# Turning quantised rows as 16-bit halves of their words instead of as f32

### What does this kernel compute?

```python
def _dynamic_quant(x, inv_smooth):
    xs = x.astype(jnp.float32) * inv_smooth
    scale = jnp.maximum(jnp.max(jnp.abs(xs), axis=-1, keepdims=True) / QMAX, 1e-08)   # QMAX = 127
    return jnp.clip(jnp.round(xs / scale), -QMAX, QMAX), scale

# x: the output of the LoRA layer, base + SCALING * lora_out, 2048 rows of 512
x_flat = x.reshape(-1, H).astype(jnp.bfloat16)
qg, sg = _dynamic_quant(x_flat, inv_gate)
qu, su = _dynamic_quant(x_flat, inv_up)
gate_out = (qg @ w_gate.T) * sg * s_wgate[None, :]        # 256 columns
up_out = (qu @ w_up.T) * su * s_wup[None, :]
inter = jax.nn.silu(gate_out) * up_out
inter = jnp.clip(inter, -SWIGLU_LIMIT, SWIGLU_LIMIT).astype(jnp.bfloat16)
qi, si = _dynamic_quant(inter, inv_inter)
out = (qi @ w_down.T) * si * s_wdown[None, :]             # 512 columns
```

### Which lines change?

The words that hold a quantised row are read as pairs of 16-bit values; the low half of each word is turned, with a bf16 identity `ident16` that ScalarE makes once in the attention phase. The result lands in PSUM as 16-bit values and is read as 16-bit integers, so a plain copy to fp32r replaces the subtraction of the magic number. The same blocks are turned, in the same order and with the same semaphores.

```diff
--- before.py
+++ after.py
@@ -24,6 +24,7 @@
 I32 = mybir.dt.int32
 U32 = mybir.dt.uint32
 I8 = mybir.dt.int8
+I16 = mybir.dt.int16
 ALU = mybir.AluOpType
 ACT = mybir.ActivationFunctionType
 AX = mybir.AxisListType
@@ -691,7 +692,7 @@
         "s_gate_up": keep["x_in"][:, 1, :].rearrange("p (w c) -> p w c", w=2), "s_down": keep["x_in"][:, 0, :],
         "lang_i": sb("lang_i", [P, TILES], I32), "lang": sb("lang", [P, TILES]), "bias": sb("lang_bias", [P, TILES, EXPERTS]),
         "expert_i": sb("expert_i", [P, EXPERTS], I32), "expert": sb("expert_index", [P, EXPERTS]),
-        "magic": sb("magic", [P, 1]), "minus_magic": sb("minus_magic", [P, 1]),
+        "ident16": sb("ident16", [P, P], BF16), "magic": sb("magic", [P, 1]), "minus_magic": sb("minus_magic", [P, 1]),
     }
 
 
@@ -1103,6 +1104,7 @@
                     nc.scalar.activation(w["lora_b"][:, :], w["lora_b"][:, :], ACT.Copy, scale=LORA_SCALE).then_inc(lora_made, 1)
 
             act.dma_start(w["lang_i"][:, :], io["languages_by_row"]).then_inc(lang_loaded, 16)
+            nc.scalar.activation(w["ident16"][:, :], ident[:, :], ACT.Copy)
 
             def keep_outs(bank):
 
@@ -1445,7 +1447,8 @@
                     else:
                         wait(pe, quant_kept[1], n)
                     for k in range(KT):
-                        ins = nc.tensor.transpose(bank[:, k * P:(k + 1) * P], quant[:, b, which, k * P:(k + 1) * P], ident[:, :])
+                        words = quant[:, b, which, k * P:(k + 1) * P].bitcast(BF16).rearrange("p (c h) -> p c h", h=2)
+                        ins = nc.tensor.transpose(bank.bitcast(BF16)[:, k * P:(k + 1) * P], words[:, :, 0], w["ident16"][:, :])
                     ins.then_inc(done, 1)
                 return turn_one
 
@@ -1473,7 +1476,8 @@
                 else:
                     pe.wait_ge(i_kept, n)
                 for k in range(IT):
-                    ins = nc.tensor.transpose(gate_turned_in[:, k * P:(k + 1) * P], i_quant[:, b, k * P:(k + 1) * P], ident[:, :])
+                    words = i_quant[:, b, k * P:(k + 1) * P].bitcast(BF16).rearrange("p (c h) -> p c h", h=2)
+                    ins = nc.tensor.transpose(gate_turned_in.bitcast(BF16)[:, k * P:(k + 1) * P], words[:, :, 0], w["ident16"][:, :])
                 ins.then_inc(i_turned, 1)
 
             def down(n):
@@ -1536,8 +1540,7 @@
 
                     wait(act, products_done[which], n - 1)
                     act.wait_ge(done, n + 1)
-                    nc.scalar.activation(quant_t[:, b, which, :, :], bank[:, :].rearrange("p (k c) -> p k c", k=KT), ACT.Identity,
-                                         bias=minus_magic[:, 0:1]).then_inc(quant_kept[which], 1)
+                    nc.scalar.activation(quant_t[:, b, which, :, :], bank.bitcast(I16)[:, 0:HID].rearrange("p (k c) -> p k c", k=KT), ACT.Copy).then_inc(quant_kept[which], 1)
                 return keep_one
 
             def round_x(which):
@@ -1561,8 +1564,7 @@
                 act.wait_ge(i_turned, n + 1)
 
                 wait(act, down_done, n - 1)
-                nc.scalar.activation(i_quant_t[:, b, :, :], gate_turned_in[:, 0:INTER].rearrange("p (k c) -> p k c", k=IT), ACT.Identity,
-                                     bias=minus_magic[:, 0:1]).then_inc(i_kept, 1)
+                nc.scalar.activation(i_quant_t[:, b, :, :], gate_turned_in.bitcast(I16)[:, 0:INTER].rearrange("p (k c) -> p k c", k=IT), ACT.Copy).then_inc(i_kept, 1)
 
             in_order([(high_folded, 0), (keep_inter, 4), (round_x(0), 2), (weigh_best, 1), (round_x(1), 2), (keep_quant(0), 2), (keep_hidden, 1), (split_x, 0),
                       (keep_quant(1), 2), (to_bf16, 1), (gate_sigmoid, 2)])
```

### What did one profiled run look like?

How to read it: one execution, slowest core, us unless ns; L and a number is a source line. 1 busy time by engine, 2 the same in 40 slices (tenths; PEclk the granted TensorE clock), 3 DMA queues, 4 the chain that set the end, 5 groups by cost and what they waited for, 6 DMA issues and landing times. The chain is left out here.

```text
span 2024.6 us, 51654 instructions
## 1 busy us (share of the span) xinstructions
PE 1986.4 (98%) x15184; PEld 1816.7 (90%) x15184; DVE 1616.7 (80%) x5063; ACT 1606.0 (79%) x3902; POOL 639.8 (32%) x827
## 2 busy tenths in 40 slices
PE   7999999999998999999999999999999999998998
PEld 6888888888887999999999999999999999998997
DVE  2678777777767988888888888888888888876997
ACT  3278888888878888888888888888888888885554
POOL 0067667667662212212212212212212212220000
PEclk9999999999998999999999999999999999999999
DMA  6744444433357788788788788779789778781111
GB/s 180 193 136 128 120 121 130 125 112 103 105 170 229 257 277 296 258 278 300 251 281 299 254 278 302 261 269 303 255 274 302 262 268 302 263 287 58 43 53 48
DMA packets 344561, 426.61 MB, mean 211 GB/s; under 512 B 31953, under 2 KB 279633, under 8 KB 344466
## 3 DMA queue, kind: packets, MB, share of 16 engines
q1 hardware_dynamic: 307072, 292.95, 45.8%
q0 software_dynamic: 36288, 132.14, 19.2%
q10 hardware_dynamic: 1106, 0.38, 0.1%
HBM read 370.68 MB, written 54.67 MB: 210 GB/s over the span
## 5 line engine op out<-in xcount | busy, mean ns | idle before, releaser
L1192 PE MATMUL outs<-probs_t,v_seq 128*128 128x128 f32 x4096 | 541.0, 275 | 0.0
L984 DVE CUSTOM_DVE_ANT_0 scored<-scores,mask_rows 128x544 f32<-128x544 f32 x512 | 368.4, 720 | 168.7 <-issue 149.5
L1192 PEld LDWEIGHTS outs<-probs_t,v_seq 128*128 128x128 f32 x4096 | 497.6, 192 | 0.1
L1058 ACT ACTIVATE probs<-scored,top 128x544 f32<-128x544 f32 x512 | 388.4, 759 | 2.4 <-DVE top L984 2.3
L1087 ACT ACTIVATE probs_t<-cached_t 128x512 f32<-128x512 f32 x512 | 304.3, 594 | 41.2 <-PE cached_t L1173 39.6
L1069 ACT ACTIVATE k_hi<-k_seq 128x544 fp32r<-128x544 f32 x416 | 275.3, 662 | 42.6 <-PE scores L1159 41.1
L1173 PE MATMUL cached_t<-ident,probs 128*128 128x128 f32 x2048 | 308.3, 273 | 0.6 <-ACT probs_t L1087 0.6
L1003 DVE TENSOR_TENSOR k_lo<-k_seq,k_hi 128x544 fp32r<-128x544 f32 x416 | 294.6, 708 | 9.2 <-ACT k_hi L1069 7.5
L944 POOL COPY rows_now<-value_rows 128x4 uint32 (+1 forms) x63 | 19.7, 312 | 836.5 <-PE outs L1192 836.5
L946 POOL DMA_INDIRECT v_seq<-in_v_cache,rows_now x252 | 252.7, 1003 | 91.3 <-issue 91.0
L1159 PE MATMUL scores<-k_lo,q_hi 128*128 128x288 f32 x832 | 275.3, 331 | 5.4 <-DVE top L984 5.3
(11 more groups left out here) (181 smaller groups left out, 3555.1 us busy)
## 6 DMA issues: line engine op xcount, KB each, us to landing
k_seq<-in_k_turned SPq DMA_DIRECT2D x1024, 128.0 KB, 5.3
q_kept<-x_in SPq DMA_DIRECT2D x128, 256.0 KB, 2.3
q_seq<-q_kept SPq DMA_DIRECT2D x64, 512.0 KB, 6.7
mask_rows<-mask_rows_kept SPq DMA_DIRECT2D x64, 272.0 KB, 4.7
v_seq<-in_w_turned SPq DMA_DIRECT2D x48, 256.0 KB, 3.7
v_kept<-x_in SPq DMA_DIRECT2D x128, 64.0 KB, 2.4
v_seq<-in_wo_turned SPq DMA_DIRECT2D x16, 512.0 KB, 4.0
k_kept<-x_in SPq DMA_DIRECT2D x32, 256.0 KB, 2.3
```

Source lines behind the costliest of these rows:

```text
L984: nc.vector.tensor_tensor_reduce(scored[:, unit % 2, :], scores[:, FIRST:LAST], mask[par][:, :], -SCALE, 3.0e38, ALU.add, ALU.min, top[:, ...
L1058: nc.scalar.activation(probs[:, s, :], scored[:, unit % 2, :], ACT.Exp, bias=top[:, s:s + 1], scale=-1.0, accum_out=total[:, s:s + 1]).the ...
L1192: ins = nc.tensor.matmul(outs[:, i, quad * P:(quad + 1) * P], v_seq[par][:, c, h * D:(h + 1) * D], probs_t[:, unit % 2, c, :], start=(c == ...
```

### How fast was the old version?

| | before |
| --- | --- |
| time, median of three | 2030.49 us |
| profiled execution: its own time, its span | 2026.42 us, 2024.6 us |
| granted TensorE clock, mean | 0.995 of full |
| TensorE busy over the span | 1986.4 us (98%) |
| VectorE busy | 1616.7 us (80%) |
| ScalarE busy | 1606.0 us (79%) |
| GpSimd busy | 639.8 us (32%) |

### Faster or slower?

About level: a run takes 0.17% less time than it did.

The changed kernel took 2027.25 us (median of 21 runs), the kernel before 2030.53 us (median of 21 runs beside them). The ratio is 0.9983, with an interval of 0.9976 to 0.9990: 3.5 us faster by the ratio, 2.0 to 4.9 by its interval. That is under 0.2%. One of the 13 executions of the kernel before that ran beside two of the later kernels took 4029.63 us; it is left out of the ratios, and its cause is open.

A forecast was written before the change was run, and what follows sets the result against it. TensorE was taken to set the second layer's pace, with a tighter loop through ScalarE's copy of the hidden rows. 0.27 and perhaps 0.07 us made 0.34 a tile, 5.4 in 16 tiles: 2030.5 - 5.4 = 2025.1 us, between 2022.0 and 2029.5.

The forecast's parts named there:

- That the kernel would get faster, and where: Second layer, where TensorE sets the pace: 5.4 us less in 16 tiles; chance 0.68 of over 0.2% faster.
- That the up group would gain almost nothing: Up transposes run beside ScalarE's copy of the hidden rows; their 0.18 us turn almost wholly into a longer wait.
- The price of one transpose, by its columns: TensorE, 128 columns in 16 bits: 0.064 us at 0.00044 us a column, against 0.11 in f32, saving 0.045 each.
- The feared slowdown by reading every second half: A 16-bit transpose slows from 0.11 to 0.14 us; ten in 16 tiles add 4.8 us, 2035.3 us; chance of slower 0.05.
- 0.34 us a tile: Gain on TensorE in each second-layer tile: 0.27 us from gate and inner transposes and perhaps 0.07 more.
- a rest from the up group: Perhaps 0.07 us a tile more, beyond the 0.27 us of the gate and inner transposes.
- The term for the gate and inner groups: These transposes stand ahead of ScalarE's copy of the hidden rows, so their 0.27 us a tile are gained.
- ScalarE's shorter copies do not matter: ScalarE's copies (0.69 us) may get a little shorter, but in the steady stretch nothing waits for them.
- VectorE as the next limit: VectorE is busy for 35.55 of 38.30 us, 8.89 a tile, so about 0.6 us a tile is to be had.

### Why was the prediction nearly right on the time and too high on the gain?

- **That the kernel would get faster, and where.** The forecast was 2025.1 us within 2022.0 to 2029.5, 5.4 us less; measured were 2027.25 us, 3.5 us less by the ratio 0.9983 (2.0 to 4.9). Sign and range held. The stated chances did not favour what came: 0.68 stood on a gain of over 0.2%, and the gain is 0.17%.

- **The main cause.** In the second layer TensorE's chain sets the pace of the tiles, before (busy for 38.30 of 38.30 us) and after. The 16-bit gate and inner transposes shorten it: four transposes add 0.24 us to the chain in place of 0.44, two add 0.13 in place of 0.22. The tile period falls from 9.57 to 9.39 us, 0.19 us by the terms of the chain, times 16 tiles about 3.0 us. With the gate group alone in 16 bits the period was 9.41 us and the time 2027.61 us beside 2030.33: that group is most of the gain.

- **That the up group would gain almost nothing: right.** It runs beside ScalarE's copy of the turned hidden rows, for which the LoRA product waits. With the up group alone in 16 bits the period was 9.56 us and the time 2030.21 us. With the hidden rows turned one stage earlier in the changed kernel the wait for ScalarE was gone, the period 9.23 us and the time 2023.87 us; the same reordering in the kernel before left 9.56 us and 2030.34 us.

- **The price of one transpose, by its columns: right in kind, a little too high.** The estimate, worked out from the columns of one-pass products, was 0.064 us; the 16-bit transposes start 0.06 us apart, which is 128 columns at 0.00044 us without the fixed 0.008 us that the estimate had on top. The f32 ones start 0.11 us apart, as 128 columns do at the f32 rate of the LoRA product (0.16 us for 188). So one transpose saved 0.05 us in place of 0.045. The weight loads do not set this spacing: a 16-bit transpose behind an f32 one starts after 0.11 us, an f32 one behind a 16-bit one after 0.06. The feared slowdown by reading every second half did not come.

- **The step that failed: 0.34 us a tile.** It was made of 0.27 (six transposes at 0.045) and 0.07 (a rest from the up group). The term for the gate and inner groups left out that the product right behind a 16-bit group gets longer: the down product rose from 0.93 to 1.00 us, the wide product from 1.78 to 1.83. Net, the two groups brought 0.13 and 0.04 us, 0.17 in place of 0.27. When the f32 transposes of x were put between the gate group and the down product, the down product was back at 0.93 us and the period fell to 9.32. With the hidden rows turned earlier, the LoRA product too took 0.60 us behind 16-bit up transposes and 0.55 behind f32 ones. The likely reason is the product's first weight load, which takes 0.11 us and is covered by an f32 transpose in front (0.11 us) but not by a 16-bit one (0.06); no run takes it apart further. The Trainium skill, "TensorE: Matmul & The Clock Gate", section "LDWEIGHTS (loading the stationary operand)", gives a load as its columns divided by 1.2 in ns, an estimate of 0.107 us for 128 columns. The down product's first two loads, 0.11 us apart, agree; the first load of an f32 block to be transposed, behind the 16-bit group, does not, as the next starts 0.06 us later.
- **The rest of that sum.** The term for the up group was at most 0.02 in place of 0.07. The LoRA product waited for ScalarE's copy in the kernel before already, and from the start of the hidden rows' transpose to its first weight load it is 0.64 us before and after, so nothing was left to gain there. A further 0.02 us in the gate and up products had not been counted, and the rest is rounding.

- **ScalarE's shorter copies do not matter: right to 0.02 us.** The quantised copies fell from 0.69 to 0.60 us. With f32 transposes and only these copies shortened, the period was 9.55 us and the time 2030.16 us beside 2030.94 (ratio 0.9995, 0.9985 to 1.0005).

- **VectorE as the next limit: not reached by the change.** The room beside it was forecast as about 0.6 us a tile; by the same numbers it is 9.58 - 8.89 = 0.69. VectorE was busy for 36.27 of 38.30 us in the changed kernel and still waited 0.30 us a tile for the layer's rows. With the hidden rows turned earlier it comes onto the path: their transpose waits for VectorE's result and adds 0.30 us in place of 0.12.

### What carries over to other kernels?

When an instruction is shortened on the engine that sets the pace, follow the chain to its next two neighbours: what runs beside it (here a ScalarE copy that swallowed the up group's gain whole) and what comes right behind it (here a large product, which took 0.07 us longer behind the shorter transposes). Price a group of small transposes by their columns at the rate of their type, and try a 16-bit group ahead of other transposes rather than ahead of a product with many columns. A change that opens a wait is a reason to look at the order of stages again: a swap that was worth nothing before the change brought 0.16 us a tile after it.

### What did the runs show of the hardware beside this?

- ScalarE's time for a copy out of PSUM did not go with the type: 128x512 int16 with a plain copy took 0.60 us, f32 words with a plain copy 0.60 too, and f32 words with Identity and a bias tile 0.69. Function and bias were changed together.

- TensorE's granted clock may fall at the seam behind attention. Windows of the kernel before, where it stayed up with the engine busy for 3.59 of 5.00 us, and of the changed kernel, where it fell (us, PE, PEld, DVE, ACT, POOL, clock, DMA):

```profile
1855.00:1860.00 5.00, 3.59 (x24) 3.26 (x23) 1.65 (x5) 2.36 (x4) 0.00 (x0) 1.00 0.18 56
```

```profile
1855.00:1860.00 5.00, 2.81 (x11) 2.14 (x12) 1.38 (x2) 1.88 (x2) 0.00 (x0) 0.81 0.20 52
```

A granted clock of 1.00 is the upper of its two levels, 2.4 GHz; a mean under it has part of the window at the lower, 1.2 GHz. In the runs with one group in 16 bits the mean over 1855 to 1865 us was 0.66. Of 27 executions of the kernel before on one chip, the two with a mean clock of 0.995 took 2026.66 and 2026.89 us, and the twenty with 0.992 took 2029.55 to 2032.16. That is as much as the whole change is worth, so in a pair of single executions it can hide it or double it. Why the clock falls in one execution and not in another is open.

- Why the gate and up products take 0.02 us less with shorter copies is open too.
